# Routed experts on gathered tiles of 256 token pairs instead of on all tokens

**Profiler page.** How to read it: one execution, slowest core, us unless ns; L and a number is a source line. 1 busy time by engine, 2 the same in 40 slices (tenths; PEclk the granted TensorE clock), 3 DMA queues, 4 the chain that set the end, 5 groups by cost and what they waited for, 6 DMA issues and landing times.

```text
span 2305.3 us, 31806 instructions; the slowest of 8 cores (2295.3 to 2305.3 us)
## 1 busy us (share of the span) xinstructions
PE 2084.4 (90%) x10642; PEld 889.0 (39%) x10642; DVE 1136.7 (49%) x1953; ACT 921.7 (40%) x1189; POOL 226.7 (10%) x181
## 2 busy tenths in 40 slices
PE   3799888879778888888888899999999999999999
PEld 1344445544222222222222244444444444444444
DVE  5460477664586776676676512313333333333333
ACT  3545466643357777777777511010010110110110
POOL 3400121210340000000000000000000000000000
PEclk9899899998879999999999999999999999999999
DMA  7225212413501202201003343033054152242203
GB/s 189 52 50 82 57 66 74 102 56 63 183 10 45 42 4 45 45 1 45 36 1 37 62 58 55 1 55 55 5 81 62 28 81 38 38 73 37 37 10 146
DMA packets 99355, 127.31 MB, mean 55 GB/s; under 512 B 22144, under 2 KB 71680, under 8 KB 99072
## 3 DMA queue, kind: packets, MB, share of 16 engines
q0 software_dynamic: 79888, 54.80, 17.6%
q1 hardware_dynamic: 19312, 70.48, 9.4%
HBM read 163.08 MB, written 16.98 MB: 78 GB/s over the span
## 4 chain that ended last, share of the span: by engine, by line
PE 78%; DVE 8%; issue 5%; ACT 5%; DMA 2%; DVEq 0%; POOL 0%; ACTq 0%; POOLq 0%; SPq 0%
PE ps L749 29%; PE ps L761 14%; PE ps L666 8%; ACT arena L929 5%; PE ps L447 5%; PE ps L652 5%; PE ps L638 4%; DVE arena L1237 3%; PE ps L550 3%; PE ps L692 2%; PE ps L424 2%; PE ps L559 1%; DMA arena<-WvT 1%; PE ps L576 1%; DVE arena L1206 1%
## 5 line engine op out<-in xcount | busy, mean ns | idle before, releaser
L749 PE MATMUL ps<-arena 128*128 128x512 bf16 x3072 | 666.0, 380 | 1.5 <-DVE arena L1218 1.5
L929 ACT ACTIVATE arena<-ps 128x1024 bf16<-128x1024 f32 x512 | 514.2, 1024 | 181.8 <-PE ps L652 174.5
L1237 DVE TENSOR_TENSOR arena<-arena 128x1024 bf16<-128x1024 bf16 x512 | 379.6, 751 | 200.5 <-ACT arena L929 200.3
L844 ACT ACTIVATE arena<-ps 128x512 bf16<-128x512 f32 x192 | 114.6, 597 | 820.9 <-PE ps L749 820.8
L749 PEld LDWEIGHTS ps<-arena 128*128 128x128 bf16 x3072 | 301.0, 98 | 365.3 <-issue 4.3
L666 PE MATMUL ps<-arena 128*65 128x512 bf16 x1024 | 334.8, 410 | 87.2 <-DVE arena L1237 86.5
L761 PE MATMUL ps<-arena 128*128 128x512 bf16 x1536 | 332.5, 379 | 0.0
L1261 DVE TENSOR_TENSOR arena<-arena,ps 128x512 bf16<-128x512 bf16 x128 | 88.0, 687 | 288.4 <-PE ps L749 288.4
L1274 DVE TENSOR_TENSOR arena<-arena,ps 128x512 f32<-128x512 f32 x192 | 132.0, 687 | 197.4 <-PE ps L761 197.4
L652 PE MATMUL ps<-arena 64*128 64x512 bf16 x1024 | 210.4, 408 | 20.4 <-DVE arena L1198 16.7
L761 PEld LDWEIGHTS ps<-arena 128*128 128x128 bf16 x1536 | 150.3, 98 | 181.2
(11 more groups left out here) (143 smaller groups left out, 1537.7 us busy)
## 6 DMA issues: line engine op xcount, KB each, us to landing
arena<-x SPq DMA_DIRECT2D x32, 512.0 KB, 4.0
arena<-erel_d SPq DMA_DIRECT2D x16, 992.0 KB, 8.7
x_d<-arena SPq DMA_DIRECT2D x16, 512.0 KB, 2.7
arena<-x_d SPq DMA_DIRECT2D x16, 512.0 KB, 13.7
arena<-cmb_d SPq DMA_DIRECT2D x16, 512.0 KB, 8.4
arena<-gate_w POOLq DMA_DIRECT2D x16, 512.0 KB, 10.8
arena<-up_w POOLq DMA_DIRECT2D x16, 512.0 KB, 12.6
arena<-down_w POOLq DMA_DIRECT2D x16, 512.0 KB, 14.2
```

What stands on the lines that cost most here:

```text
L749: m = e.matmul(bank(2 * (i % 3) + which), w[:, ci, (k % 2) * 128:(k % 2 + 1) * 128], xnT[:, ci, tb * 512:(tb + 1) * 512], start=(ci == 0), ...
L844: e.activation(sg[i % 4], bank(2 * (i % 3)), AF.Silu).then_inc(a_si, 1)
L929: e.activation(attn[s % 4], ps[:, (s % 2) * 1024:(s % 2) * 1024 + 1024], AF.Exp).then_inc(a_ex, 1)
L1237: e.tensor_tensor(av_, av_, est[hp % 2][:, :, f0:f0 + 512], ALU.mult).then_inc(d_bm, 1)
```

**Starting point.**

| what | before |
|---|---|
| time, median of 3 runs | 2306.64 us (2306.23 to 2307.65) |
| profiled execution: its time / span of the slowest core | 2307.06 us / 2305.3 us |
| PE busy | 2084.4 us (90%) |
| DVE busy | 1136.7 us (49%) |
| ACT busy | 921.7 us (40%) |
| POOL busy | 226.7 us (10%) |
| chain that ended last | PE 78%, DVE 8%, issue 5%, ACT 5%, DMA 2% |
| DMA | 127.31 MB, mean 55 GB/s |

**Reference program.**

```python
sg = xf @ shared_gate_w.T                       # shared expert, hidden 2048
su = xf @ shared_up_w.T
shared_out = jax.nn.silu(sg) * su @ shared_down_w.T
topk_idx, w, _scores = _route(xf, router_w, correction_bias)   # 4 of 16 experts a token
combine = jnp.zeros((S, E), xf.dtype).at[jnp.arange(S)[:, None], topk_idx].add(w)
g = jnp.einsum('sc,ech->esh', xf, gate_w)       # 16 experts, 1024 -> 256
u = jnp.einsum('sc,ech->esh', xf, up_w)
h = jax.nn.silu(g) * u
hw = h * combine.T[:, :, None]                  # zero for 12 of the 16 experts
routed = jnp.einsum('esh,ehc->sc', hw, down_w)
return (shared_out + routed).reshape(B, T, C)
```

**Patch.**

- Ahead of use, all 24 blocks of weights are cast and packed into DRAM (`wall_d`, one row of 6144 bf16 a partition: gate, up, down) by 72 GpSimd DMAs beside layer 0 and attention; each layer-0 tile of normalized tokens is also stored (`xn_d`), and VectorE waits for the store before it overwrites the tile.
- One VectorE instruction of a `dispatch()` follows each attention step: it counts tokens an expert (from two matmuls of prefix sums), gives each (token, choice) pair a slot in tiles of 256 slots of one expert, and each of 47 tiles its expert. 64 indirect DMAs scatter the token numbers into the slots.
- In the last stage each of the 47 tiles fetches its expert's weights (`wt`, 128 rows of 12 KB) and its tokens (`xg`, two gathers of 128 rows of 2 KB) by indirect DMA, transposes the tokens on TensorE, does gate, up and down in 256 slots and stores the result rows (`os_d`). Matmuls of the shared expert (192 items, `shared(q)`) are put between the parts of a tile, the rest after the last tile. At the end 64 indirect gathers bring each token's four rows back, and VectorE adds them with their weights to `yacc`.
- The value bias is added to `yacc` during the first tiles of the last stage, no longer during attention; the first queries and keys are made after the fourth tile of values, and the selection's transposes are gone.

```diff
+    wall_d = nc.dram_tensor("wall_d", [24 * 128, WROW], BF16, kind="Internal")
+    xn_d = nc.dram_tensor("xn_d", [T, C], BF16, kind="Internal")
+    list_d = nc.dram_tensor("list_d", [NTL * 256, 1], U32, kind="Internal")
+    os_d = nc.dram_tensor("os_d", [NTL * 256, C], BF16, kind="Internal")
...
+    wt = [bv_(129, WROW), bv_(145, WROW)]
...
+    wgs = [bv_(161 + 4 * i, 2048).rearrange("p (c q) -> p c q", c=8) for i in range(2)]
...
+    xg = [bv_(188 + 4 * i, 2048).rearrange("p (b c) -> p b c", b=2) for i in range(2)]
...
+    def sh_done(h):
+        units, q = 3.15 * (h + 1), 0
+        while q < 192 and units >= (4 if q % 48 < 16 else 1):
+            units -= 4 if q % 48 < 16 else 1
+            q += 1
+        return q
+
...
+    def sh_item(q):
+
+        G, k = q // 48, q % 48
+        return (G, 16 * G + k, None) if k < 16 else (G, None, 32 * G + k - 16)
...
+                e.dma_start(out=wds[G % 2][:, 2 * (D % 2):2 * (D % 2) + 2, :], in_=wall_r[16 + D][:, 4096:6144]).then_inc(sd_ld[G % 2], 16)
+                loaded += 1
+            if j:
+                e.wait_ge(a_dn, 2 * j)
+                e.wait_ge(d_dnr, 2 * j)
...
+        def pack(n):
+
+            D, c = n // 3, (n % 3) * 2048
+            e.dma_start(out=wall_r[D][:, c:c + 2048], in_=Hd["wall"].ap()[D * 128:(D + 1) * 128, c:c + 2048]).then_inc(
+                pk_r if D < 16 else pk_s, 16)
+
+        def xn_store(t):
+            e.wait_ge(d_xf, t + 1)
+            e.dma_start(out=xn_d.ap()[t * 128:(t + 1) * 128, :], in_=xn1f).then_inc(xn_st, 16)
+
         for t in range(NT):
...
+            pack(2 * t)
+            pack(2 * t + 1)
+            if t >= 3:
+                xn_store(t - 3)
...
+
+                e.wait_ge(d_dsp, 1)
+                e.wait_ge(li_st, 16)
+                e.wait_ge(jp_ld, 32)
+                for n in range(64):
+                    e.indirect_dma_start(out=list_d.ap(), out_offset=bass.IndirectOffsetOnAxis(ap=slotk[:, n:n + 1], axis=0),
+                                         in_=tokid[:, n % 16:n % 16 + 1], in_offset=None).then_inc(tl_st, 16)
+
...
+        for j in range(NTL):
+            if j == 0:
+                e.wait_ge(d_bm, 448)
+            elif j == 1:
+                e.wait_ge(d_bm, 512)
+            else:
+                e.wait_ge(p_dnr, 4 * (j - 1))
+            e.indirect_dma_start(out=wt[j % 2], out_offset=None, in_=wall_d.ap()[0:16 * 128, :],
+                                 in_offset=bass.IndirectOffsetOnAxis(ap=widx[:, j:j + 1], axis=0)).then_inc(wt_ld[j % 2], 16)
+            if j == 0:
+                e.wait_ge(p_kq, 64)
+                e.wait_ge(ix_ld, 16)
+            if j >= 2:
+                e.wait_ge(p_trr, 2 * (j - 1))
+            for b in range(2):
+                e.indirect_dma_start(out=xg[j % 2][:, b, :], out_offset=None, in_=xn_d.ap(),
+                                     in_offset=bass.IndirectOffsetOnAxis(ap=idx[:, 2 * j + b:2 * j + b + 1], axis=0)).then_inc(xg_ld[j % 2], 16)
+            if j == 1:
                 e.wait_ge(bv1_ld, 16)
-                e.wait_ge(ya_ld, 16 * NT)
...
+        for n in range(4 * NT):
+            t, k = n // 4, n % 4
+            if n >= 7:
+                e.wait_ge(d_cb, n - 6)
+            e.indirect_dma_start(out=cg[n % 7], out_offset=None, in_=os_d.ap(),
+                                 in_offset=bass.IndirectOffsetOnAxis(ap=slotk[:, k * 16 + t:k * 16 + t + 1], axis=0)).then_inc(cg_ld[n % 7], 16)
...
+            if t == 3:
+                for i in range(8):
+                    if i >= 2:
+                        e.wait_ge(d_kq, i - 1)
+                    elif i == 1:
+                        e.wait_ge(a_sig, 1)
+                    for _ in kq(0, i):
+                        pass
...
+        def tr(j, b):
+            e.wait_ge(xg_ld[j % 2], 32 * (j // 2 + 1))
+            e.wait_ge(a_tre, 2 * j + b)
+            for ci in range(8):
+                m = e.transpose(bankb(3)[:, ci * 128:(ci + 1) * 128], xg[j % 2][:, b, ci * 128:(ci + 1) * 128], ident_bf[:])
+            m.then_inc(p_trr, 1)
+
...
+            e.wait_ge(wt_ld[j % 2], 16 * (j // 2 + 1))
+            e.wait_ge(a_tre, 2 * j + 2)
+            for which, done, left in ((0, p_gr, a_sir), (1, p_ur, d_hr)):
+                e.wait_ge(left, j)
+                for hc in range(2):
+                    for ci in range(8):
+                        c = which * 2048 + ci * 256 + hc * 128
+                        m = e.matmul(bank(4 + which)[:, hc * 256:(hc + 1) * 256], wt[j % 2][:, c:c + 128], xgT[:, ci, :],
+                                     start=(ci == 0), stop=(ci == 7))
+                m.then_inc(done, 1)
+
+        def dn(j, b):
+            for hf in range(2):
+                e.wait_ge(a_dn if hf == 0 else d_dnr, 2 * j + b)
+                if b == 0 and hf == 0:
+                    e.wait_ge(d_hr, j + 1)
+                for hc in range(2):
+                    c = 4096 + hc * 1024 + hf * 512
+                    m = e.matmul(bank(6 + hf), hr[:, hc * 256 + b * 128:hc * 256 + (b + 1) * 128], wt[j % 2][:, c:c + 512],
+                                 start=(hc == 0), stop=(hc == 1))
+                m.then_inc(p_dnr, 1)
+
+        def shared(q):
...
         e.wait_ge(a_ex, 512)
         e.wait_ge(d_oe, 64)
         e.wait_ge(d_ot, 32)
-        for G in range(6):
-            for k in range(8):
-                D = G * 4 + k // 2
-                if k % 2 == 0:
-                    e.wait_ge(g_ld[D % 3], 16 * (D // 3 + 1))
-                    e.wait_ge(u_ld[D % 3], 16 * (D // 3 + 1))
...
-                    n = (G * NT + t) * 2 + hf
-                    if n >= 2:
-                        e.wait_ge(d_dn, n - 1)
-                    for k in range(8):
-                        m = e.matmul(bank(6 + n % 2), hid[:, k, t * 128:(t + 1) * 128], wd[G % 2][:, k, hf * 512:(hf + 1) * 512],
-                                     start=(k == 0), stop=(k == 7))
-                    m.then_inc(p_dn, 1)
+        tr(0, 0)
+        tr(0, 1)
+        for j in range(NTL):
+            gu(j)
+            if j + 1 < NTL:
+                tr(j + 1, 0)
+            for q in sh_half(2 * j):
+                shared(q)
...
+                tr(j + 1, 1)
+            for q in sh_half(2 * j + 1):
+                shared(q)
+            dn(j, 1)
...
@@ -913,6 +1110,7 @@
 
     def act_l1(e, a, prev):
         e.wait_ge(p_lt, 1)
+        e.wait_ge(xn_st, 16 * NT)
...
                 e.wait_ge(p_xt, 2 * t)
+                e.wait_ge(xn_st, 16 * t)
             else:
...
+                    e.wait_ge(d_cb, adds[1])
+                e.tensor_add(ys, ys, bank(2)).then_inc(d_sd, 1)
+                adds[0] = n + 1
+
+        def dne(j, b):
+            e.wait_ge(p_dnr, 4 * j + 2 * b + 2)
...
+        def comb(t, k):
+            n = 4 * t + k
+            e.wait_ge(cg_ld[n % 7], 16 * (n // 7 + 1))
+            e.wait_ge(d_sd, adds[0])
+            if n:
+                e.wait_ge(d_cb, n)
+            e.scalar_tensor_tensor(yacc[:, t, :], cg[n % 7], wk[:, k * 16 + t:k * 16 + t + 1], yacc[:, t, :],
+                                   ALU.mult, ALU.add).then_inc(d_cb, 1)
+            adds[1] = n + 1
...
+                shared(q)
+            dne(j, 1)
+        for t in range(NT):
+            for q in sh_tail(t):
+                shared(q)
+            for k in range(4):
+                comb(t, k)
```

More of the change, by code:

```diff
@@ L8 @@
 BF16 = mybir.dt.bfloat16
+U32 = mybir.dt.uint32
 AF = mybir.ActivationFunctionType
@@ L24 @@
 KCAP = 1536.0
+NTL = 47
+WROW = 6144
 def prep_weights(inp):
@@ L55, in prep_weights, with rows @@
     w["corr_bias"] = np.ascontiguousarray(g("L1_ffn_correction_bias"))
[L56 to L60, removed]
+    def rows(gate, up, down):
+        cols = [m.reshape(8, 128, 256).transpose(1, 0, 2).reshape(128, 2048) for m in (gate, up)]
+        return np.concatenate(cols + [down.reshape(2, 128, C).transpose(1, 0, 2).reshape(128, 2048)], axis=1)
+    gw, uw, dw = g("L1_ffn_gate_w"), g("L1_ffn_up_w"), g("L1_ffn_down_w")
+    sgT, suT, sdT = g("L1_ffn_shared_gate_w").T, g("L1_ffn_shared_up_w").T, g("L1_ffn_shared_down_w").T
+    blocks = [rows(gw[x], uw[x], dw[x]) for x in range(E)]
+    for D in range(8):
+        q = slice(D * 256, (D + 1) * 256)
+        blocks.append(rows(np.ascontiguousarray(sgT[:, q]), np.ascontiguousarray(suT[:, q]), np.ascontiguousarray(sdT[q])))
+    w["wall"] = np.ascontiguousarray(np.concatenate(blocks, axis=0))
+    jp = np.empty((128, 48), dtype=np.float32)
+    jp[:, :47] = np.arange(47, dtype=np.float32)
+    jp[:, 47] = np.arange(128, dtype=np.float32)
+    w["jp"] = jp
+    w["tokid"] = (np.arange(NT, dtype=np.uint32)[None, :] * 128 + np.arange(128, dtype=np.uint32)[:, None])
     w["ident_bf"] = np.eye(128, dtype=np.float32).astype(ml_dtypes.bfloat16)
@@ L372, in gpsimd_prog @@
                 e.dma_start(out=wv1, in_=wv1_r).then_inc(wv1_ld, 16)
-        e.wait_ge(d_xf, NT)
+        for t in range(NT - 3, NT):
+            xn_store(t)
         e.wait_ge(p_lg, NT)
```

(111 more changed lines are left out.)

292 lines of the change are left out of this document (182 added, 110 removed).

**Outcome.** The changed kernel takes 2777.55 us (median of 4 runs, 2753.79 to 2800.06) against 2307.14 us for the kernel before in the same runs: 1.20 times as long (95% interval 1.1908 to 1.2091), 470 us more. The profiled execution took 2753.79 us, its slowest core 2751.9 us.

The account below looks back on a forecast made before the run. It took the TensorE-bound last stage (1015 us) to become bound by token waits: 47 periods of 20.3 us (955 us) plus a 130 us tail, 1085 us; attention's head gains 15, layer 0 loses 10; 2380 us, between 2200 and 2520.

Parts of the forecast that it names:

- the mechanism and the latency: Tile loop: tokens issued when the tile two before is finished, wanted 3.7 us later, landing after an estimated 10 us.
- a period of 20.3 us times 47 is 955 us: Last stage's tile loop: 10 us until tokens land plus 10.3 us of work after them, for each of 47 tiles.
- idle gaps in each tile may also lower the clock: Tile loop: a possible lower TensorE clock from waits in each tile, given no size.
- the matmuls of a tile at 12.4 us: Tile loop, TensorE at full clock: 6.9 us of routed matmuls and transposes, 5.5 us of shared matmuls a tile.
- the bank wait: Tile loop: about 1.5 us a tile, as shared down's one PSUM bank waits for VectorE's 0.69 us addition.
- the tail: Last stage after the tiles: 64 gathers and combinations with the rest of the shared work add about 130 us.
- layer 0, 10 us forecast: Layer 0: loses about 10 us to the token stores.
- Attention's head: Start of attention: gains about 15 us because GpSimd additions that held VectorE move away.
- The strongest way to the other side: Tile loop: tokens land in 6 to 7 us, period 16.5 us, stage 900 us, kernel about 2200 us; faster 0.33.

**Why the prediction was wrong.**

It forecast 2380 us, between 2200 and 2520 us, and slower with a chance of 0.65. The direction was right; 2777.55 us lies far above the range.

**The main cause of the outcome** is the exposed gather of tokens. With only the order of GpSimd's gathers changed, tokens ahead of weights and as soon as their buffer is free, the kernel took 2332.62 instead of 2777.55 us: 445 of the 470 us lost. The gathered tiles do save TensorE's time, as meant, but GpSimd asked for a tile's tokens only about when TensorE began the gate and up of the tile before. TensorE wanted them 3.7 us later, they took some 10 us to come, and TensorE, in its fixed order, could do nothing else meanwhile.

**Right: the mechanism and the latency.** The prediction said that tokens are issued when the tile two before is finished, are wanted 3.7 us later and land after 10 us, so that TensorE stands 6.3 us in each tile. The trace shows 3.66 us, 9.7 us in the tile looked at (10.0 us in the median of the tiles) and 332.7 us in 45 waits, 7.4 us each. The latency is as forecast; the wait is longer because GpSimd issued the first gather 0.93 us (median) after TensorE had begun gate and up, where the sum had both start together. It cost some 35 us more than forecast over the loop. The Trainium skill, in "DMA: Bandwidth & Descriptors", section "Anatomy of one DMA — SWDGE (gpsimd) path", fits a DMA as about 2.0 us plus the bytes at 436 GB/s; an estimate from that page for the 1.57 MB of weights is 5.6 us. The trace doesn't agree: here, with two token gathers behind them and all eight cores at it, they landed 8.5 us after issue (median), so the measurement decides.

**The step that failed: "a period of 20.3 us times 47 is 955 us",** the price of one turn of the tile loop. It priced every matmul at full clock and left the clock to one sentence ("idle gaps in each tile may also lower the clock") without a term. The loop took 1081 us on core 0. The granted clock was 0.78 in it, with four 512-column matmuls taking 1.91 us behind a gap and 1.02 us ahead of it: TensorE went down to 1.2 GHz after standing idle for 7 us. The same 3778 instructions kept it busy 680 us; 559 us when the tokens came early; and 563 us (core 6; 560 to 597 us over the cores) when the gaps were filled with matmuls that nobody needed, which made the loop 48 to 91 us shorter, core for core. So the missing term is about 120 us. Together with the longer wait it is more than the 126 us by which the loop missed, because the sum had the matmuls of a tile at 12.4 us, 583 us in all, and at full clock they were 559 us. This is the case that the Trainium skill describes in "TensorE: Matmul & The Clock Gate", section "HAM oscillation — how this bites in real kernels": a DMA wait in every turn of a loop returns the engine to the slow clock each time. By that section, the trace agrees, with 0.78 in the loop and 0.98 once the wait is gone.

**Mis-sized: the bank wait was right in the loop, the tail was not.** Shared down writes to a single PSUM bank, which VectorE's addition has to empty each time; the 1.5 us a tile for that (70 us) measured 64 us, and a second bank took it to 0.8 us. The tail behind the last tile was given 130 us and took 206 to 213. TensorE and VectorE take turns in it: two downs and additions, then four combinations of 1.29 us, 12.3 us a token tile, at a clock of 0.66. The forecast gave no working for its 130 us. A second bank took the tail only to 173 to 184 us.

**Mis-sized: layer 0, 10 us forecast, 62 to 80 measured over the cores.** Each token store stood behind two packings of 512 KB in GpSimd's DMA queue and landed 10.6 us after issue; VectorE waited 54 us for stores and TensorE 61 us for VectorE. With the packings moved to attention the store landed in 3.7 us and layer 0 took 268 to 276 us on six cores, about the 269 to 277 us of before. But the key and query weights then came late (94 us of waits on core 0), and the kernel took 2781.42 us, no less than with the change as it was.

**Missing: the 64 scatters.** The prediction had no term for the indirect DMAs that write token numbers into the tiles' slots. In the profiled execution the four cores of one die had 766 to 775 us of attention instead of about 700, and lost the difference in just the 80 us in which the 64 scatters of single words were issued back to back. Spread over four pairs of heads they cost nothing visible in the profile, and the kernel took 2702.59 instead of 2777.55 us. Every profile with the burst has the stall, on four or six cores, and neither of the two with spread scatters has it; its mechanism is open.

**Attention's head**: the forecast gave it 15 us less, and on core 0 attention took 8 us less (704 to 696 us). The additions did move away, but TensorE got a new wait there, 19.7 us on core 5, where attention's first output now waits for the load of the residual; that load took 31.6 us to land (13.7 before). That it was the packings that slowed the load is argued from the DMA share of 1.02 ahead of attention, not tried.

In sum for core 5, against the forecast: loop +146 us (1101), tail +80 (210), layer 0 +52, attention +82, head of layer 1 +5, together 365 of the 372 us by which 2752 lies above 2380. (The forecast's own terms, 2307 - 1015 + 1085 - 15 + 10, come to 2372, not 2380 us; the 8 us change nothing.)

The strongest way to the other side, 2200 us by tokens that land in 6 to 7 us, didn't happen by itself. With tokens asked for earlier and a second bank the profiled execution took 2239.83 us, with tokens asked for earlier and scatters spread 2266.62 us, against 2307.06 us before the change. So gathered tiles can win, if by little in what was measured, and the order of issue was what made them slower.

**What to carry to other kernels.**

Read from the program when each gather can be issued and when it is wanted, and give it the whole distance its buffers allow: moving two gathers up by about a tile was worth 445 us here, with not one byte or instruction less. A wait inside a loop may have to be priced twice, as itself and as the slow clock of the work behind it (330 and 120 us here). A transfer put "beside" a stage isn't free: whatever shares its queue waits behind it (layer 0, then the key weights), and cutting matmuls by a third helps only where the new chain is still TensorE's.

**What was not expected of the hardware.**

- 64 indirect DMAs of 128 single words, issued about 1.3 us apart, nearly stopped TensorE, VectorE and ScalarE of the four cores of one die for some 70 us, while the DMA share in that stretch was 0.17; the other die ran the same instructions undisturbed. In the five profiles with this burst it was now one die and now the other, once one die and half of the other. The word writes spaced about 4 us apart did no such thing in two profiles.
- With early tokens, indirect and plain DMAs together moved 201 to 208 GB/s a core, on eight cores at once, at a DMA share of 0.63 to 0.68; weights of 12 KB rows were hardly waited for (0.5 to 10.9 us in the whole loop).
- After 7 us of idleness TensorE ran at 1.2 GHz, and 30 matmuls of no use in each gap shortened the loop by 72 us in the mean of the cores.
